# Causal attention, shared-key attention and experts: norms and shifts as single operations, rounded products for gate and up, down products two steps behind

**Profile.** The page is one execution under the profiler, slowest core; times in us unless marked ns, Lnnn a source line. Parts: engine busy times, 40 slices in busy tenths (PEclk is TensorE's granted clock), DMA queues, the critical chain, the costliest instruction groups (busy, mean ns, idle before and its releaser), DMA issues. The chain is left out here.

```text
span 5237.0 us, 145329 instructions
## 1 busy us (share of the span) xinstructions
PE 4778.7 (91%) x60536; PEld 3186.8 (61%) x60536; DVE 4420.7 (84%) x9195; ACT 3291.3 (63%) x6471; POOL 2861.5 (55%) x2935
## 2 busy tenths in 40 slices
PE   7899997899999999999999999999988999978978
PEld 3333333677777777777777777777764555444445
DVE  7898897999989998999899989999966777577565
ACT  4787785666666666666666666666653777645522
POOL 1220202878877887787778767877752101035624
PEclk7998998999999999999999999999996999878989
DMA  0000100000000000000000000000000000000000
GB/s 24 1 1 1 32 5 24 26 11 12 13 26 10 12 13 26 10 12 16 26 10 14 11 26 10 14 10 15 5 28 1 2 2 2 9 8 1 1 1 17
DMA packets 51746, 63.43 MB, mean 12 GB/s; under 512 B 12820, under 2 KB 41258, under 8 KB 50322
## 3 DMA queue, kind: packets, MB, share of 16 engines
q1 hardware_dynamic: 51090, 54.14, 3.5%
HBM read 25.17 MB, written 4.19 MB: 6 GB/s over the span
## 5 line engine op out<-in xcount | busy, mean ns | idle before, releaser
L1607 POOL TENSOR_TENSOR x<-x,b_cross 128x512 f32<-128x512 f32 x768 | 990.2, 1300 | 123.1 <-DVE b_cross L1459 123.1
L1613 POOL TENSOR_TENSOR x<-x,b_norm 128x512 f32<-128x512 f32 x768 | 793.2, 1043 | 275.5 <-ACT b_norm L1295 275.0
L1216 PE MATMUL psum<-b_w_vo,b_mixed 128*128 128x128 f32 x6144 | 747.8, 275 | 0.3
L1216 PEld LDWEIGHTS psum<-b_w_vo,b_mixed 128*128 128x128 f32 x6144 | 723.3, 192 | 10.8 <-issue 0.5
L704 DVE TENSOR_REDUCE a_top<-psum 128x1 f32<-128x512 f32 x1024 | 639.3, 682 | 89.6 <-PE psum L519 87.5
L1288 ACT ACTIVATE b_square<-psum 128x512 f32<-128x512 f32 x768 | 466.0, 607 | 338.5 <-PE psum L1139 315.7
L631 ACT ACTIVATE a_prob<-psum 128x512 f32<-128x512 f32 x1024 | 557.7, 603 | 144.6 <-PE psum L535 137.8
L1455 DVE TENSOR_TENSOR x<-psum,b_table 128x512 f32<-128x512 f32 x768 | 518.8, 676 | 12.7 <-ACT b_square L1288 11.2
L1459 DVE TENSOR_TENSOR b_cross<-psum,b_table 128x512 f32<-128x512 f32 x768 | 520.6, 678 | 0.0
L1337 ACT COPY b_mixed<-psum 128x512 f32<-128x512 f32 x768 | 417.7, 602 | 147.2 <-PE psum L1201 147.2
L1467 DVE TENSOR_REDUCE b_bounded<-b_square 128x8 f32<-128x512 f32 x768 | 500.3, 671 | 10.5 <-ACT b_square L1288 6.4
(11 more groups left out here) (341 smaller groups left out, 10617.3 us busy)
## 6 DMA issues: line engine op xcount, KB each, us to landing
b_prev<-b_xs_x SPq DMA_DIRECT2D x24, 384.0 KB, 3.5
ab<-in_L_ffn_Wqkv SPq DMA_DIRECT2D x6, 1024.0 KB, 7.1
b_shifted_x<-y SPq DMA_DIRECT2D x24, 224.0 KB, 2.6
b_shifted_f<-y SPq DMA_DIRECT2D x48, 112.0 KB, 2.1
ab<-in_L_ffn_Wqkv SPq DMA_DIRECT2D x6, 512.0 KB, 7.5
ab<-in_L_ffn_Wo SPq DMA_DIRECT2D x6, 512.0 KB, 9.0
b_prev<-b_xs_x SPq DMA_DIRECT2D x24, 112.0 KB, 3.4
x<-in_L_attn_x SPq DMA_DIRECT2D x4, 512.0 KB, 6.8
```

Source lines behind the costliest of these rows:

```text
L1216: made = e.matmul(banks[n][:, 0:D], mixed[:, h, :], w_vo[l % 2][:, h, :], start=h == 0, stop=h == 2 * PAIRS - 1)
L1607: e.tensor_tensor(turned, turned, crossing[:, :, ::-1, :], ALU.add).then_inc(sem["roped"], 1)
L1613: e.tensor_tensor(rh, rh, bcast(norm[i % 2][:, 1, HPC * c:HPC * (c + 1)], 2, LDIM), ALU.mult).then_inc(sem["scaled"], 1)
```

**Old kernel.**

| what | value |
|---|---|
| time, median of 3 runs | 5227.61 us |
| profiled execution: its time / its span | 5238.27 us / 5237.0 us |
| busy share of the span: PE, DVE, ACT, POOL | 91%, 84%, 63%, 55% |
| granted TensorE clock, mean | 0.95 |
| last VectorE addition of C, start (timeline) | 4576.72 us |
| window 4700 to 4960 us (D): PE, DVE, ACT, POOL busy | 227.11, 181.72, 142.31, 139.46 us, clock 0.91 |
| VectorE idle in C's tail, up to 4545.78 us (timeline) | 12.94 us, behind TensorE |
| reciprocals of D on VectorE (groups) | 8 of 3353 ns |
| E, four float32 passes of gate and up in a row, 5102.87 us (timeline) | 1.88 us |
| E, two down products in turn begin (timeline) | 5104.59 and 5107.20 us: 2.61 us a step |

**Reference program.**

```python
x = x + _L1_attn_ref(_layernorm(x), ...)     # C: 16 heads of 8, causal softmax
X = _layernorm(x)                            # input of the last block
nx = _rmsnorm(X, g1)                         # D
Q = (nx @ Wq.T).reshape(B, S, 4, 32).transpose(0, 2, 1, 3)
Kc, Vc = nx @ Wkc.T, nx @ Wvc.T              # one key and value head
attn = softmax(einsum('bhsd,btd->bhst', Q, Kc) / sqrt(32))
X = X + einsum('bhst,btd->bhsd', attn, Vc) @ Wo.T
xf = _rmsnorm(X, g2)                         # E
rw = softmax(xf @ Wr.T + expert_bias)        # the two best, their shares again by softmax
h = silu(einsum('td,efd->etf', xf, eW1)) * einsum('td,efd->etf', xf, eW3)
eo = einsum('etf,edf->etd', h, eW2)          # 8 experts, and the shared one alike
x = x + X + shared + sum over e of combine * eo
```

**Modification.**

- Norms: in C's tail (`moe.enter`, after the last shift) both norms of batch 0 of D are made; the norms of D's later batches and of E's are put into the list operation by operation instead of in lumps.
- Shift: its three operations in A, C and D are steps of their own, a slot apart; the transposes behind them come two slots later in A and C, one later in D.
- GpSimd's splits of query and key in A and C go in pairs of row tiles.
- D: the division is made as exp(-ln(sum)) on ScalarE and a product on VectorE, in place of a copy and a reciprocal; the attention's weights are loaded before the experts'.
- E: gate and up are three products of rounded parts (high x high, low weight x high, high weight x low) in place of one in float32; weights and inputs are split by ScalarE and GpSimd. The down product comes two steps behind, with three hidden buffers.

```diff
-    def norm_piece(self, slot, src, dst, done, piece):
+    def norm_piece(self, slot, src, dst, done, piece, rms=False):
...
+        rooted = 2 * TILES + (2 if rms else 0)
...
+        elif piece < rooted:
+            if piece == 2 * TILES:
+                made = e.tensor_tensor(tmp, mean, mean, ALU.mult)
+            else:
+                made = e.tensor_tensor(var, var, tmp, ALU.add)
+        elif piece == rooted:
...
-            put(base - 1, "shift", i, part)
+            for n in range(3):
+                put(base + n, "shift", i, part, n)
             for n in range(chunks):
-                put(base + 3 + SIDE + 2 * n, "turn_q2", i, chunks * part + n)
+                put(base + 5 + SIDE + 2 * n, "turn_q2", i, chunks * part + n)
...
+                    if piece == 2:
+                        q.wait_ge(sem["raised"], parts * i + part + 1)
+                        e.tensor_tensor(low, top[:, tiles, :], high.bitcast(F32), ALU.subtract).then_inc(sem["shifted"], 1)
...
+                    if moe and i == 4 * BATCH - 1 and part == parts - 1 and piece == 2:
+                        q.wait_ge(sem["rotated"], 2 * BATCH)
+                        at, turned = slot["turn_x", BATCH - 1, CHUNKS - 1]
+                        q.wait_ge(filled[at], turned)
+                        for c in range(CHUNKS):
+                            at, concluded = slot["conclude", 0, c]
+                            q.wait_ge(emptied[at], concluded)
+                        moe.enter()
...
+                pairs = [slice(t, t + 2) for t in range(0, TILES, 2)]
+                for t in pairs:
+                    e.tensor_copy(h[:, t], src[:, t]).then_inc(*chain.step())
...
-        for n in range(6):
-            put(begin + 3 * n, "norm", b, *divmod(n, 3))
+        if b:
+            for piece in range(NORM_PIECES):
+                put(begin - 60 + piece, "norm", b, 0, piece)
+            for piece in range(RMS_PIECES):
+                put(begin - 60 + NORM_PIECES + 2 + piece, "norm", b, 1, piece)
...
-            put(base + (h + 1) * SCORES // 2, "shift", u, h)
+            for piece in range(3):
+                put(base + (h + 1) * SCORES // 2 + piece, "shift", u, h, piece)
             for g in range(2):
-                put(base + (h + 1) * SCORES // 2 + 3 + 2 * g, "turn_q2", u, 2 * h + g)
+                put(base + (h + 1) * SCORES // 2 + 4 + 2 * g, "turn_q2", u, 2 * h + g)
...
         put(base + SCORES + LAG + 4, "finish", u)
+        put(base + SCORES + LAG + 6, "invert", u)
+        put(base + SCORES + LAG + 8, "divide", u)
...
+    def enter(self):
+        for piece in range(NORM_PIECES):
+            self.piece(0, False, piece)
+        self.chip.vector.wait_ge(self.sem["normed"], 1)
+        for piece in range(RMS_PIECES):
+            self.piece(0, True, piece)
...
+            load_experts()
...
+            e.preload_act_table_set("natural_log_exp_and_others")
...
-                    e.copy(sums[i % 2][:, :], banks[7]).then_inc(sem["copied"], 1)
+                    e.activation(sums[i % 2][:, :], banks[7], ACT.Ln).then_inc(sem["copied"], 1)
+                if kind == "invert":
+                    q.wait_ge(sem["copied"], i + 1)
+                    e.activation(sums[i % 2][:, :], sums[i % 2][:, :], ACT.Exp, scale=-1.0).then_inc(sem["inverted"], 1)
...
+                    moe.piece(i, bool(rms), piece)
...
+                if kind == "divide":
+                    q.wait_ge(sem["inverted"], i + 1)
                     q.wait_ge(sem["taken"], i + 1)
-                    e.reciprocal(sums[i % 2][:, :], sums[i % 2][:, :]).then_inc(*chain.step())
-                    q.wait_ge(*chain.now())
                     e.tensor_tensor(ot[i % 2][:, :], ot[i % 2][:, :], sums[i % 2][:, :], ALU.mult).then_inc(sem["finished"], 1)
...
+NORMS_A_STEP, HIDDEN = 4, 3
...
+        if b:
+            for piece in range(RMS_PIECES):
+                order.append(("norm", b, piece))
+                if piece % NORMS_A_STEP == NORMS_A_STEP - 1:
+                    yield
...
-                    order.append(("down", *waiting))
-                waiting = b, expert, c
+                waiting.append((b, expert, c))
+                if len(waiting) > HIDDEN - 1:
+                    order.append(("down", *waiting.pop(0)))
...
+    products = ((0, 0), (0, 1), (1, 0))
...
-        gate, hid = [sb(f"gate{n}", [BANK]) for n in range(2)], [sb(f"hid{n}", [BANK]) for n in range(2)]
+        w_parts = [[sb(f"w{k}_{part}", [EXPERTS + 1, D], F32R) for part in ("high", "low")] for k in (1, 3)]
+        ynt_parts = [[sb(f"ynt_{part}{n}", [SEQ], F32R) for part in ("high", "low")] for n in range(2)]
+        gate, hid = [sb(f"gate{n}", [BANK]) for n in range(2)], [sb(f"hid{n}", [BANK]) for n in range(HIDDEN)]
...
-                    e.matmul(banks[n], (w1t if kind == "gate" else w3t)[:, expert, :],
-                             ynt[b % 2][:, BANK * c:BANK * (c + 1)], start=True, stop=True).then_inc(filled[n], 1)
+                    q.wait_ge(sem["raised"], CHUNKS * b + c + 1)
+                    q.wait_ge(sem["parted"], 2)
+                    for m, (part_x, part_w) in enumerate(products):
+                        if part_x:
+                            q.wait_ge(sem["lowered"], CHUNKS * b + c + 1)
+                        made = e.matmul(banks[n], w_parts[0 if kind == "gate" else 1][part_w][:, expert, :],
+                                        ynt_parts[b % 2][part_x][:, BANK * c:BANK * (c + 1)], start=m == 0, stop=m == 2)
+                    made.then_inc(filled[n], 1)
...
+            for n, w in enumerate((w1t, w3t)):
+                e.copy(w_parts[n][0][:, :, :], w[:, :, :]).then_inc(sem["parted_high"], 1)
...
+                    e.copy(ynt_parts[b % 2][0][:, chunk], ynt[b % 2][:, chunk]).then_inc(sem["raised"], 1)
...
+                    chip.norm_piece(b % 2, y[:, batch(b), :], yn[b % 2], sem["normed"], step[2], True)
...
-                    if j > 1:
-                        before, ended = slot["down", *gates[j - 2][1:]]
+                    if j >= HIDDEN:
+                        before, ended = slot["down", *gates[j - HIDDEN][1:]]
                         q.wait_ge(filled[before], ended)
-                    e.tensor_tensor(hid[j % 2][:, :], gate[j % 2][:, :], banks[n], ALU.mult).then_inc(emptied[n], 1)
+                    e.tensor_tensor(hid[j % HIDDEN][:, :], gate[j % 2][:, :], banks[n], ALU.mult).then_inc(emptied[n], 1)
...
+            for n, w in enumerate((w1t, w3t)):
+                q.wait_ge(sem["parted_high"], n + 1)
+                e.tensor_tensor(w_parts[n][1][:, :, :], w[:, :, :], w_parts[n][0][:, :, :].bitcast(F32),
+                                ALU.subtract).then_inc(sem["parted"], 1)
...
+                if kind == "turn":
+                    high, low = (a[:, BANK * step[2]:BANK * (step[2] + 1)] for a in ynt_parts[b % 2])
+                    q.wait_ge(sem["raised"], CHUNKS * b + step[2] + 1)
+                    e.tensor_tensor(low, ynt[b % 2][:, BANK * step[2]:BANK * (step[2] + 1)], high.bitcast(F32),
+                                    ALU.subtract).then_inc(sem["lowered"], 1)
```

More of the change, by code:

```diff
@@ L343, in mha_order, with mha_stage @@
     return order
-def mha_stage(chip, name, w_names, biases, rot, causal, local=None):
+def mha_stage(chip, name, w_names, biases, rot, causal, local=None, moe=None):
     nc, ins, x, ident, banks = chip.nc, chip.ins, chip.x, chip.ident, chip.banks
@@ L720, in vector_ @@
[L720 to L723, removed]
+                    if piece == 0:
+                        for back in range(3):
+                            at, reduced = slot[firsts[number[end_of_part[i, part]] - 1 - back]]
+                            q.wait_ge(emptied[at], reduced)
+                        e.tensor_reduce(top[:, tiles, :], top2[i % 2][:, tiles, :, :].rearrange("p t c g -> p t g c"), AX.X,
+                                        ALU.max, negate=True).then_inc(sem["topped"], 1)
@@ L724, in vector_ @@
+                    if local and i == 4 * BATCH - 1 and part == parts - 1 and piece == 2:
                         q.wait_ge(sem["rotated"], 2 * BATCH)
@@ L771, in split @@
                     to = dst[:, :, :, m * dim:(m + 1) * dim]
[L772 to L776, removed]
+                    for t in pairs:
+                        if parts[m] == "h":
+                            made = e.tensor_copy(to[:, t], h[:, t].bitcast(F32))
+                        else:
+                            made = e.tensor_tensor(to[:, t], src[:, t], h[:, t].bitcast(F32), ALU.subtract)
+                        made.then_inc(*((done, 1) if m == rest[-1] and t == pairs[-1] else chain.step()))
             for step in order:
@@ L1701, in shared_order @@
         put(base + SCORES + LAG + 4, "finish", u)
+        put(base + SCORES + LAG + 6, "invert", u)
+        put(base + SCORES + LAG + 8, "divide", u)
         put(base + SCORES + LAG + 10, "conclude", u)
-    rank = dict(shift=-1, take=0, finish=0, first=1, second=2, sums=3, values=4)
```

(31 more changed lines are left out.)

116 lines of the change are left out of this document (66 added, 50 removed).

**Effect.** New time over old: 0.976, so faster.

The kernel after takes 5104.0 us (median of 4 runs, 5100.34 to 5110.06) where the kernel before takes 5227.6 us: a ratio of 0.976, 95% interval 0.9735 to 0.9786, or 124 us less. The prediction said 5169 us, 8 times in 10 between 5130 and 5203 us.

The account below looks back on a forecast made before the run. The prediction took TensorE to set the end from about 4578 us on, so gains come from its waits and own work: 9 + 25 + 3 + 13 + 9 = 59 us off 5227.6, about 5169 us, 8 times in 10 between 5130 and 5203.

Parts of the forecast that it names:

- The shifts in pieces change little elsewhere: Outside the stages it priced, the prediction expected little from issuing the shift's operations separately and gave no gain in time.
- 25 us for D: Shared-key attention: of 43.6 us that TensorE's scores wait for VectorE's reduction, mostly behind norms and reciprocals, 25 us would go.
- 9 us at the meeting of C and D: Between causal and shared-key attention: moving batch 0's norms earlier removes 13.3 us, but some 4 us of weight transfer comes out.
- 3 us for the last reciprocal: Tail of the shared-key attention: with reciprocals moved to ScalarE, the last one leaves the tail, minus 3 us.
- Splitting the weights hides under the first batch's norm: Start of the experts: splitting the weights for the rounded products would be hidden and cost no time.
- 22 us for the experts: Experts: minus 13 us from rounded gate and up products and minus 9 us from down products two steps behind.
- the 9 us said: Experts: down products two steps behind remove most of the 13.0 us TensorE waits before them, minus 9 us.
- the 0.09 us each that was taken: Experts: three rounded products take 0.78 us against about 0.87 us for one gate or up product in a stream.
- the 56 us more that not streaming would have cost: Experts, the strongest contrary case: rounded products not streaming cost 144 x 0.39 = 56 us more, time about 5238 us.
- not 13: Experts: 144 gate and up products, each 0.09 us shorter as three rounded products, would save 13 us.

**Why the prediction was wrong.**

The main cause of the measured 124 us is that VectorE's lumps (reciprocals of 3.35 us, whole norms, shifts held by GpSimd) no longer stop TensorE: what a lump costs is the stop and then, in most cases, a stretch at 1.2 GHz behind it. A lump is a run of VectorE operations, or one long one, with no reduction of the scores between; the stages are those of the reference (A the first full attention, C the causal one, D the shared-key attention, E the experts), timed from first to last power (ScalarE's exponentials) or, in E, from first to last gate. D went from 323.2 and 314.7 us in two profiles of the kernel before to 269.4 us, A from 776.2 and 755.1 to 728.3 us (728.3 to 737.2 in twelve profiles with the same A): together 72 us of the 111 that the spans differ by against the second profile, 102 of the 138 against the first. The prediction counted lumps in D and ahead of it alone, and only their length.

- **"The shifts in pieces change little elsewhere" was wrong.** This step, which put A and C at nothing, failed outright. A gained 27 to 48 us in the profiles, 18 at least if the longest of the twelve is taken. On the kernel before, the shifts in steps (transposes later) alone took 36 us off the median, GpSimd's splits in pairs alone 17 us; with the splits made long again in the kernel after, the time stayed at 5105.5 us. The reason was in the profile: three times in A the shift's subtraction took up to 2.28 us instead of 0.19 because GpSimd held it, TensorE stood for up to 3.6 us, and the clock fell to 0.50. With GpSimd's splits in pairs, delays of 2.55 us in three shifts, made by a reciprocal that nothing needs, gave back 20 to 22 us of A; the long splits cost 17 to 38 us of it. Another 5 to 10 us of A are of another kind: TensorE's many short waits for reductions fell from 52.7 to 45.2 us when the steps were added to the pairs. A's granted clock of 0.84 and 0.89 in the stretches of 400 to 500 and 600 to 700 us should have been asked about.
- **25 us for D was mis-sized; it measured 45 to 54.** The mechanism was right: norms and reciprocals in lumps stopped TensorE. The waits alone are 41 us of D before (34.0 ahead of the scores, 6.5 and 0.5 elsewhere) and 5 after. The prediction took 25 us of the 43.6 ahead of the scores on the ground that some was ramp; 34.0 lay behind the ramp. And it priced no clock: the steady part ran at 0.89 before and at 1.00 after. Putting back the reciprocals alone cost 28.9 us of D, the norms alone 22.5, both 40.2, the shifts in lumps 6.8.
- **9 us at the meeting of C and D was right for what it named.** Batch 0's norms behind the meeting again cost 10.1 us. The stretch gained 15.3 us because batch 1's norms, in lumps, had also slowed the ramp by 6.4 us. What the new order of the weight loads is worth was not measured by itself.
- **3 us for the last reciprocal was right and did not show.** With reciprocals the stretch from D's last power to E's first gate is 4.5 us longer; without the splits of the experts' weights and inputs it is 4.0 us shorter. "Splitting the weights hides under the first batch's norm" was wrong by nearly these 4 us: GpSimd's two long subtractions held two small operations of that norm for 1.49 and 2.53 us, which take 0.17 us each without them.
- **22 us for the experts was nearly right (20.2 from first to last gate, against the mean of the two profiles), with the terms mixed.** The down products two steps behind are worth the 9 us said (9.5). The rounded products streamed, 0.73 us for three against 0.86 for one in float32, a little more than the 0.09 us each that was taken (the prediction wrote two products in 1.88 us and 0.87 us each; 1.88 by two is 0.94, and it is the distance of starts, 1.72 us, that gives 0.86), so the 56 us more that not streaming would have cost did not come; but they brought 7.6 us and not 13, and 3.6 net of the splits, because TensorE waited 13.9 us for the next batch's norm where it had waited 6.1. With those waits removed they are worth 10.7 us, 6.6 net.
- **C gained nothing that can be told (4 us, where the same code scatters by 11) and could have gained about 20.** Its later norms stayed in lumps, and as single operations they took 18.9 us off C and 20 off the median.

The range was too narrow for the reason that the sum was too small: each gain in D was priced as a wait's length, and the two stages that the change touched beside its purpose were given zero. What stays open is how long the low clock lasts. Behind stops of the same length at the same places it lasted 24 to 34 us in one execution of the kernel before and 3.4 to 6.8 us in another, and four stops of 2.9 to 3.3 us in D had no fall behind them in that second one. No run here tells why, and so A's share cannot be told more sharply from profiles; how much of it is stop and how much low clock stays open too.

**What to carry to other kernels.**

On a stage that TensorE sets, look for every VectorE operation or lump longer than the PSUM banks in flight can cover (three reductions of 0.68 us here), on any stage that a diff touches, and price it as its stop plus the low clock in the rows behind it. Look at GpSimd's long operations in the same way: beside one of 2.34 us a VectorE operation of 0.19 us took 2.28, so cut such operations or move them off VectorE's urgent work. Put such work between the reductions one operation at a time, and put TensorE's transposes that need its result some steps later, or the wait only moves. Profile the unchanged kernel twice before a stretch's length is explained: A differed by 21 us between two profiles of the same program.

**What the runs showed of the hardware that I had not expected.**

- Stops of TensorE of 2.0 to 3.6 us in A were followed by the lower clock (1.2 GHz) for 3.4 to 6.8 us in most cases, for 17 us in one and for 24 to 34 us in three; in the windows shown of the latter (200 to 220 us) TensorE was 93 and 97% busy and the clock did not rise. It is no fixed rule: four stops of 2.9 to 3.3 us in D had no fall behind them in one profile of the kernel before, and in a run with three delays of 2.55 us added, a fall of 3.4 us away from the delays stood behind a wait of only 0.94 us (at 462 us).
- A VectorE cast of 128x16 took 0.92 us and a subtraction of 128x16 took 2.28 us beside GpSimd operations of 1.04 and 2.34 us; with GpSimd's operations cut to 0.74 us the longest such subtraction was 0.33 us. Two VectorE operations of 128x8 took 1.49 and 2.53 us beside GpSimd's 5.18 us of weight splits, and 0.17 us each without. Reductions from PSUM kept their 0.68 us beside a GpSimd operation of 2.38 us.
- A logarithm and an exponential on ScalarE (0.60 and 0.63 us for 128x512) replace a reciprocal of 3.35 us on VectorE, with ScalarE 68% busy (176.28 of 260 us).
